# Seven block products for the experts' first layer, a third layer one expert late, and bias rows summed on GpSimd

## The diff under test

In groups 1 to 6 the first layer of a unit is computed as seven products instead of eight, by the scheme of Strassen and Winograd: the weights and the transposed nodes are quarter blocks, three sums of weight blocks (`S1`, `S2`, `S4`, and a difference in place) are made once, four sums of node blocks (`T1`, `T2`, `T4`, and one in place) once for each group, and VectorE joins the seven products in five additions. Group 0 keeps eight products and its bias rows on VectorE. In groups 1 to 6 TensorE spreads the seven third-layer tiles of the expert before among the block products, so the last expert of group 0 gets its third layer in group 1's first unit. The bias rows of groups 1 to 6 are multiplied and summed by GpSimd in the room of the loaded rows, and VectorE adds the sum once a group. The steps of `node` are cut anew, and the shares are made after a group has begun.

```diff
+    q_small q_root
...
+    half_var half_std half_rstd logits turned block_products first_copied joined weight_sums input_sums bias_summed""".split()
...
+        spent = K.acc[:].rearrange("p b a -> p (b a)")
+        S1, S2, S4 = (spent[:, k * E * P:(k + 1) * E * P].rearrange("p (e n) -> p e n", n=P) for k in range(3))
+        t_sums = m.sb("t_sums", [P, 2, HN])
+        T1, T2, T4 = t_sums[:, 0, :], t_sums[:, 1, :], spent[:, 12 * AW:12 * AW + HN]
+        first_product = K.kvw[:].rearrange("p k c -> p (k c)")[:, 0:HN]
...
+        bsum, bpart = (mix_room[:, k * IB * D:(k + 1) * IB * D].rearrange("p (j c) -> p j c", c=D) for k in range(2))
...
         FIRST_BIAS = {1: (0,), 3: (1,), 4: (2,), 5: (3,), 6: (4, 5, 6, 7)}
-        LATER_BIAS = {1: (3,), 5: (4,), 6: (5, 6, 7)}
-        EARLY = 3
...
                 def node(k, q, t, before):
-                    if k == 0:
-                        sp.wait_ge(S["z_done"], ONE + before(IB) + IB)
-                        sp.dma_start(t7[:], dr["mix"][t(IN_):t(IN_) + IN_, :].rearrange("(j p) c -> p j c", p=P)).then_inc(mix_in, 16)
+                    if k == 0 and before(1) == 0:
+                        sp.wait_ge(S["z_done"], ONE + IB)
+                        mix_rows(1)
...
+                        if t(1) + 2 < NI:
+                            sp.wait_ge(S["z_done"], ONE + t(IB) + 2 * IB)
+                            sp.wait_ge(S["biased"], ONE + E * IB + t(1))
+                            mix_rows(t(1) + 2)
...
-                    for j in range(IB):
+                    if e < E - 1:
+                        tiles(unit(e, t), 0, IB)
...
+                def tiles(u, lo, hi):
+                    for j in range(lo, hi):
...
+                def in_seven(e, q, t):
...
+                    def block(bank, weights, nodes):
+                        pe.matmul(ps_h[bank][:, 0:HN], weights, nodes, start=True, stop=True).then_inc(S["block_products"], 1)
+                    if e == 0:
+                        pe.wait_ge(S["turned"], ONE + t(1))
+                        pe.wait_ge(S["weight_sums"], ONE + 4)
+                        pe.wait_ge(S["input_sums"], ONE + t(4))
+                    pe.wait_ge(S["hidden_done"], ONE + u * HB + 3)
+                    block(0, w1[:, 0, e, 0:P], zt_at(q, 0, 0))
+                    block(1, w1[:, 1, e, 0:P], zt_at(q, 1, 0))
+                    pe.wait_ge(S["hidden_done"], ONE + u * HB + 4)
+                    block(2, S2[:, e, :], T2)
+                    block(3, w1[:, 0, e, P:2 * P], zt_at(q, 0, 1))
+                    tiles(u - 1, 0, 2)
+                    pe.wait_ge(S["first_copied"], ONE + s + 1)
+                    block(0, S1[:, e, :], T1)
+                    pe.wait_ge(S["joined"], ONE + JOINS * s + 1)
+                    block(1, w1[:, 1, e, P:2 * P], T4)
+                    tiles(u - 1, 2, 4)
+                    block(2, S4[:, e, :], zt_at(q, 1, 1))
+                    tiles(u - 1, 4, IB)
+                    pe.wait_ge(S["hidden_done"], ONE + u * HB + 7)
+                    for half in range(2):
+                        if half == 1:
+                            pe.wait_ge(S["hidden_done"], ONE + u * HB + 8)
+                        for mh in range(2):
+                            for kh in range(2):
+                                mm = pe.matmul(ps_h[LATER_BANK[2 * half + mh]][:, 0:HN], w2[:, kh, e, mh * P:(mh + 1) * P],
+                                               h1[:, kh, half * HN:(half + 1) * HN], start=(kh == 0), stop=(kh == 1))
+                            mm.then_inc(S["hidden_products"], 1)
+                    if u == NI * E - 1:
+                        tiles(u, 0, IB)
...
+                    act.wait_ge(S["block_products"], ONE + BP * s + 1)
+                    act.copy(first_product, ps_h[0][:, 0:HN]).then_inc(S["first_copied"], 1)
+                    for half, mh, joins in ((0, 0, 1), (1, 1, 3), (0, 1, 4), (1, 0, 5)):
+                        act.wait_ge(S["joined"], ONE + JOINS * s + joins)
+                        relu(0, half, mh, h1[:, mh, half * HN:(half + 1) * HN])
+                    if e == 0:
+                        shares_exp(t)
+                    if t(1) + 1 < NI:
+                        roots(e, lambda c: t(c) + c)
+                    for half in range(2):
+                        for mh in range(2):
+                            act.wait_ge(S["hidden_products"], ONE + products_before(u) + 2 * half + mh + 1)
+                            relu(1, half, mh, ps_h[LATER_BANK[2 * half + mh]][:, 0:HN])
...
+                for g in range(1, NI):
+                    pool.wait_ge(S["wts_done"], ONE + g + 1)
+                    pool.wait_ge(S["z_done"], ONE + min(g + 2, NI) * IB)
+                    for b in range(E):
+                        to = bpart if b else bsum
+                        if b > 0:
+                            pool.wait_ge(S["bias_summed"], ONE + (g - 1) * (2 * E - 1) + 2 * b - 1)
+                        pool.tensor_tensor(to, bc(bo[:, b, :], 1, IB), bc(wts[g % 2][:, :, b], 2, D), ALU.mult).then_inc(S["bias_summed"], 1)
+                        if b > 0:
+                            pool.wait_ge(S["bias_summed"], ONE + (g - 1) * (2 * E - 1) + 2 * b)
+                            pool.tensor_tensor(bsum, bsum, bpart, ALU.add).then_inc(S["bias_summed"], 1)
...
+                        shares(t)
+                    elif k == 1:
                         dve.wait_ge(S["stored"], ONE + before(1))
-                        shares(t)
-                        rows_of(q, t, 0, HALF)
-                    elif k == 1:
-                        rows_of(q, t, HALF, IB)
+                        yield from rows_of(q, t, 0, HALF)
...
+                    elif k == 6:
+                        yield from logits(t, 35, 49)
+                        if t(1) == 1:
+                            for name in range(E):
+                                dve.wait_ge(w_in[name], 48)
+                            dve.tensor_tensor(S1, w1_at(0, 1), w1_at(1, 1), ALU.add).then_inc(S["weight_sums"], 1)
+                            dve.wait_ge(S["weight_sums"], ONE + 1)
+                            dve.tensor_tensor(S2, S1, w1_at(0, 0), ALU.subtract).then_inc(S["weight_sums"], 1)
+                            dve.wait_ge(S["weight_sums"], ONE + 2)
+                            dve.tensor_tensor(S4, w1_at(1, 0), S2, ALU.subtract).then_inc(S["weight_sums"], 1)
+                    elif k == 7:
+                        if t(1) == 1:
+                            dve.wait_ge(S["hidden_products"], ONE + (E - 1) * HB + 4)
+                            dve.tensor_tensor(w1_at(0, 1), w1_at(0, 0), w1_at(0, 1), ALU.subtract).then_inc(S["weight_sums"], 1)
+                        else:
+                            dve.wait_ge(S["block_products"], ONE + BP * in_blocks(t(E)))
+                        dve.wait_ge(S["turned"], ONE + t(1))
+                        dve.tensor_tensor(T1, zt_at(q, 0, 1), zt_at(q, 0, 0), ALU.subtract).then_inc(S["input_sums"], 1)
+                        dve.wait_ge(S["input_sums"], ONE + (t(1) - 1) * 4 + 1)
+                        dve.tensor_tensor(T2, zt_at(q, 1, 1), T1, ALU.subtract).then_inc(S["input_sums"], 1)
+                        dve.tensor_tensor(zt_at(q, 0, 1), zt_at(q, 1, 1), zt_at(q, 0, 1), ALU.subtract).then_inc(S["input_sums"], 1)
+                        dve.wait_ge(S["input_sums"], ONE + (t(1) - 1) * 4 + 3)
+                        dve.tensor_tensor(T4, zt_at(q, 1, 0), T2, ALU.subtract).then_inc(S["input_sums"], 1)
+                        yield
+                        yield from logits(t, 49, E * IB)
                         dve.wait_ge(S["logits"], ONE + (t(1) - 1) * (E * IB + 1) + E * IB)
                         dve.tensor_tensor(lg[:], lg[:], bc(K.br[:], 1, IB), ALU.add).then_inc(S["logits"], 1)
                         dve.wait_ge(S["logits"], ONE + (t(1) - 1) * (E * IB + 1) + E * IB + 1)
                         less_max(t)
-                        dve.wait_ge(blocks_in, 256 * t(1))
-                        dve.transpose(zt[q].rearrange("p k n -> p (k n)"), zr).then_inc(S["turned"], 1)
-                    elif k == 6:
-                        weights(q, t)
-                    elif k == 7:
-                        dve.wait_ge(S["wts_done"], ONE + t(1) + 1)
...
+                def biased_sum(q, t):
+                    dve.wait_ge(S["bias_summed"], ONE + t(2 * E - 1))
+                    dve.wait_ge(S["expert_added"], ONE + t(E * IB) + (E - 1) * IB)
+                    dve.tensor_tensor(yb[q][:], yb[q][:], bsum, ALU.add).then_inc(S["biased"], 1)
...
+                    def join(k, products, into, banks, other):
+                        dve.wait_ge(S["block_products"], ONE + BP * s + products)
+                        dve.wait_ge(S["joined"], ONE + JOINS * s + k - 1)
+                        dve.tensor_tensor(into, banks, other, ALU.add).then_inc(S["joined"], 1)
+                    dve.wait_ge(S["first_copied"], ONE + s + 1)
```

(210 more changed lines are left out.)

10 lines of the change are left out of this document (2 added, 8 removed).

## The computation

```python
# x: 6250 x 256; 200,000 edges; E = 8 experts, all of them applied to every node
x = x + gnn(layernorm(x), edges) + mix(layernorm(x))
z = layernorm(x)
w = softmax(z @ Wr + br)                                   # 6250 x 8
h = relu(bn1(einsum('fd,edh->feh', z, W1) + b1))           # first layer, 256 -> 256
h = relu(bn2(einsum('feh,ehk->fek', h, W2) + b2))          # second layer
y = einsum('feh,ehd->fed', h, Wo) + bo                     # third layer and bias rows
out = x + einsum('fed,fe->fd', y, w)
```

## Where the time went without the edit

| | before |
|---|---|
| time, median of 3 | 4485.23 us (4475.35 to 4495.11) |
| profiled execution, its own time | 4475.34 us |
| its span | 4473.3 us |
| mean granted TensorE clock | 0.785 |
| TensorE busy in 3600 to 4350 us | 749.84 of 750 us |
| VectorE busy in 3600 to 4350 us | 461.0 of 750 us |
| ScalarE busy in 3600 to 4350 us | 255.9 of 750 us |
| GpSimd busy in 3600 to 4350 us | 0 |
| granted clock in 3600 to 4350 us | 1.00 |

### Profiler output for the unedited kernel

How to read it: one execution, slowest core, us unless ns; L and a number is a source line. 1 busy time by engine, 2 the same in 40 slices (tenths; PEclk the granted TensorE clock), 3 DMA queues, 4 the chain that set the end, 5 groups by cost and what they waited for, 6 DMA issues and landing times. The chain is left out here.

```text
span 4473.3 us, 61855 instructions
## 1 busy us (share of the span) xinstructions
PE 3031.2 (68%) x18584; PEld 2276.1 (51%) x18584; DVE 2246.0 (50%) x6615; ACT 1530.8 (34%) x4018; POOL 1494.3 (33%) x1580
## 2 busy tenths in 40 slices
PE   6455655555555556665665555655557999999999
PEld 5344544444444445555554444544446666666665
DVE  5244454454545544444444444545456666665653
ACT  2132333332333333333333333333334333333333
POOL 2445444445444444444444444444440000000000
PEclk8667666677766777777867777766778999999999
DMA  7323222223222233322323222222223010101100
GB/s 254 83 74 86 77 78 77 72 80 85 72 76 69 73 88 87 84 82 76 84 77 84 72 80 70 73 76 71 78 71 119 9 34 25 33 9 34 33 9 9
DMA packets 208686, 315.91 MB, mean 71 GB/s; under 512 B 84449, under 2 KB 142818, under 8 KB 208226
## 3 DMA queue, kind: packets, MB, share of 16 engines
q0 software_dynamic: 75360, 212.42, 17.7%
q1 hardware_dynamic: 125250, 92.39, 7.0%
q10 hardware_dynamic: 7744, 7.15, 0.5%
HBM read 279.46 MB, written 26.86 MB: 68 GB/s over the span
## 5 line engine op out<-in xcount | busy, mean ns | idle before, releaser
L755 POOL DMA_INDIRECT xg<-edge_table,idx x1564 | 1489.1, 952 | 1793.5 <-ACT y L911 790.5
L1059 PE MATMUL ps_y<-y,hotw 128*128 128x260 f32 x3512 | 1033.2, 460 | 827.1 <-DVE y L1291 619.3
L1059 PEld LDWEIGHTS ps_y<-y,hotw 128*128 128x128 f32 x3512 | 792.4, 233 | 1044.1 <-ACT hotw L970 643.0
L1433 DVE TENSOR_TENSOR acc<-acc,ps_y 128x260 f32 x439 | 186.8, 425 | 1281.8 <-remote 1003.7
L970 ACT CAST hotw<-hot 128x512 f32<-128x512 bf16 x439 | 265.8, 620 | 1034.4 <-remote 732.3
L911 ACT ACTIVATE y<-xg,w 128x65 f32 x1756 | 463.7, 337 | 8.3 <-issue 1.1
L861 ACT COPY hot_t<-ps_o 128x1024 bf16<-128x1024 bf16 x220 | 213.0, 1014 | 654.1 <-remote 497.8
L1291 DVE TENSOR_TENSOR y<-xg,ps_v 128x780 f32<-128x780 f32 x439 | 417.0, 960 | 8.8 <-DVE ps_v L1284 0.5
L1809 DVE SCALAR_TENSOR_TENSOR xg<-ps_ye,wts,xg 128x256 f32<-128x256 f32 x392 | 189.7, 484 | 400.6 <-PE ps_ye L1599 400.4
L1599 PE MATMUL ps_ye<-wo,xg 128*128 128x256 f32 x1568 | 352.7, 382 | 0.7 <-DVE xg L1809 0.7
L1589 PE MATMUL ps_h<-xg,w 128*128 128x448 f32 x896 | 348.2, 542 | 1.0 <-issue 0.5
(11 more groups left out here) (283 smaller groups left out, 3300.9 us busy)
## 6 DMA issues: line engine op xcount, KB each, us to landing
xg<-edge_table,idx POOLq DMA_INDIRECT x1564
mix_rows<-kk SPq DMA_DIRECT2D x49, 257.0 KB
xg<-mix_rows SPq DMA_DIRECT2D x7, 1799.0 KB, 8.4
xb<-in_xt SPq DMA_DIRECT2D x50, 128.0 KB
xnk<-in_x SPq DMA_DIRECT2D x50, 128.0 KB
x<-in_x SPq DMA_DIRECT2D x7, 896.0 KB, 13.1
xt<-in_xt SPq DMA_DIRECT2D x7, 896.0 KB, 13.1
xb<-in_xt SPq DMA_DIRECT2D x24, 256.0 KB
```

The costliest lines, as they stand in the source:

```text
L755: pool.indirect_dma_start(xg[:, q * OCT + u, j, :], None, dr["table"], bass.IndirectOffsetOnAxis(ap=idx[o % IDX][:, c:c + 1], axis=0)).the ...
L1059: mm = pe.matmul(ps_y[v % 2][:, 0:RW], hotw[v % 2][:, j, :], y[v % 2][:, j, :], start=(j == 0), stop=(j == CH - 1))
```

## A guess before measuring

TensorE was taken to bound the experts' part; 36.1 us saved on products, less 13 us for one pause and 2 us for lower clock, gave 21 us gained: 4464 us, between 4452 and 4484.

## Measured

Change in run time: +3.6%.

| | time, us | ratio to the kernel before | 95% interval |
|---|---|---|---|
| before, median of 8 | 4486.03 (4472.93 to 4495.11) | 1 | |
| after, median of 8 | 4644.45 (4636.68 to 4652.18) | 1.0357 | 1.0338 to 1.0375 |

The change costs 158 us where 21 were to be gained. The profiled execution after has a span of 4619.7 us at a mean granted clock of 0.775. The edges' part, which is the same in both, was about 8 us shorter in it, so the kernels are compared from where TensorE ends the second layer of group 0's last expert: 4473.3 - 3591.8 = 881.5 us before, 4619.7 - 3583.6 = 1036.1 us after, 154.6 us more. From the first block product of group 1, which starts 13.0 us later, it is 4619.7 - 3596.6 = 1023.1 us after; the experiments are compared with this.

A forecast was written before the change was run, and what follows sets the result against it.

The forecast's parts named there:

- I expect no wait in the steady units: Units outside the boundary of groups 0 and 1: VectorE has about 9.5 us before a late join would hold TensorE.
- GpSimd as the danger: Groups' bias sums: at four times VectorE's 2.0 us, TensorE waits 37 us in five groups, 4650 us; slower ending's chance 0.17.
- At 2.9 times or less nothing waits: GpSimd's fifteen operations a group: up to 2.9 times VectorE's estimated 2.0 us each, the sum holds up neither VectorE nor TensorE.
- The pause ahead of group 1: Boundary of groups 0 and 1: TensorE waits some 13 us, once, for VectorE's late weight and node sums.
- The gain of the seven products: Experts' first layer: one product of 0.752 us less in each of 48 units, 36.1 us off the path.
- The clock: Behind the single pause at the boundary of groups 0 and 1: 2 us allowed for a lower clock.

## Review

### Why the prediction was wrong

It forecast 4464 us, with a range of 4452 to 4484, from a first-layer product less in each of 48 units (36 us), a pause of 13 us ahead of group 1 with 2 us of lower clock behind it, and no wait in the steady units. It took 4644.45 us.

**The step that failed is "I expect no wait in the steady units".** VectorE's steps between the experts, the logits above all, were priced by rows of a stretch in which GpSimd does nothing, and that price was kept with GpSimd at work. In the changed kernel GpSimd's fifteen operations a group, 3.2 and 4.0 us each, start right as VectorE goes over to the next group's normalisations and router logits. In the first such step twelve of VectorE's fifteen normalisations and logits were each held until a GpSimd operation ended: a normalisation went from 0.408 to 3.36 us in the mean, logits from 0.46 to as much as 4.17 us. The next unit's joins, VectorE's additions that put the seven products together, stood behind them, and TensorE stood 33.4 us in each of five groups, 167 us, with 13 us of lower clock behind these pauses. This is the main cause. With GpSimd's work left out and nothing else changed, the kernel took 0.992 of the time before, not 1.036, and the part from group 1 on was 180 us shorter. With the same operations run beside the joins instead, it took 0.994, and with each cut into seven of 256 elements the longest wait of TensorE for a join fell from 33.5 to 1.8 us. The loss lies there, and not in the joins: these took 0.625 and 1.09 us, where 0.6 and 1.1 had been estimated, and cost TensorE nothing.

**GpSimd as the danger was right, the way was not.** The prediction's slower ending had the bias sum come late, with 4650 us if GpSimd were four times as slow as VectorE. GpSimd was 1.6 to 2.0 times as slow as the 2.0 us estimated for VectorE, and the first group's sum was ready at 3704.5 us, 64 us before VectorE took it at 3768.7; some 36 of these 64 are the pause itself. That 4650 lies near the measured time is chance. "At 2.9 times or less nothing waits" looked for a wait on a result (by the forecast's own 83 us and 2.0 us, the limit is 2.8). The wait that came was inside VectorE's instructions, which show as busy while GpSimd holds them, and no semaphore stands for it.

**The pause ahead of group 1** was forecast at some 13 us and measured 13.0: VectorE comes late with the weight and node sums behind expert 6's bias rows.

**The gain of the seven products** was forecast at 0.752 us a unit and came out at 18.15 - 17.32 = 0.83 us, 40 us in 48 units; beside the product taken out, the seven third-layer tiles take 6.05 us where they took 6.12. With the pause and the clock behind it taken off, 40 - 13 - 2 = 25 us remain. In the trace of the version without GpSimd's work the part from the end of group 0's last second layer is 25.4 us shorter than in the kernel before. That version measured 0.9921 (0.9896 to 0.9946) of the time before, and one with all bias rows on VectorE 0.9940 (0.9921 to 0.9958), which is 27 us of 4447. So the forecast gain of 21 us was a little small, and it came only where nothing was held.

**The clock** was a term of 2 us for one pause and became one for six. Behind the pause of 13 us it was right: up to the second layer that unit took 13.34 us, the next one 11.30. Stretches of the changed kernel ahead of, in and behind the pause of 33 us within group 1 (busy us of PE, PEld, DVE, ACT, POOL, then granted clock, DMA share, GB/s):

```profile
3652.00:3669.00 17.00, 17.00 (x58) 10.77 (x57) 14.74 (x17) 6.23 (x11) 16.61 (x6) 1.00 0.00 1
3674.00:3706.00 32.00, 0.00 (x0) 0.00 (x0) 31.89 (x21) 0.00 (x0) 29.88 (x9) 0.53 0.18 29
3707.00:3712.00 5.00, 5.00 (x10) 3.48 (x11) 3.51 (x6) 2.23 (x3) 0.00 (x0) 0.50 0.00 0
3712.00:3717.00 5.00, 5.00 (x18) 3.46 (x17) 2.90 (x8) 0.76 (x1) 0.00 (x0) 0.88 0.00 2
```

The granted clock is 0.53 in the pause and 0.50, the level of 1.2 GHz, in the 5 us of work behind it. That unit took 54.09 instead of 17.32 us, 36.8 more, of which 33.5 are the pause and 3.3 the clock; in the four groups behind it the unit lost 35.6 to 36.1 us. Over five groups that is 180 us, and 180 - 25 = 155 us is what the two traces differ by, 154.6, and the measured 158 within 3.

### What to carry to other kernels

Work given to an idle GpSimd isn't free for VectorE: before moving it, list VectorE's instructions that read two inputs from SBUF, or have the form of the normalisation (`TENSOR_SCALAR` from SBUF to SBUF), and would run at the same time; each can be held for one whole GpSimd operation. Either run GpSimd beside VectorE work that reads PSUM, or cut its operations short; from group 1 on, and compared with no GpSimd work at all, the first cost 1.8 us and the second 36 us, where long operations beside the held kind cost 180 us. And a price read in a stretch where an engine was idle holds only as long as it is.

### What the runs showed of the hardware

- A VectorE `TENSOR_SCALAR` of only 7 elements a partition took 1.98 us beside a GpSimd operation and 0.17 us without: the hold goes by GpSimd's instruction, not by VectorE's size.
- The two engines took turns: no second held instruction got in before GpSimd's next operation, so twelve of the fifteen normalisations and logits of one step, each under half a microsecond when alone, were held one after another, 42 us in all.
- GpSimd hardly noticed: its multiplications took 3.19 to 3.25 us and its additions 3.96 to 4.02 us, with VectorE held or not.
- Cutting an operation of 1792 elements into seven of 256 made GpSimd's total 1.34 times as long (430 against 321 us).
